# Row terms of a cross-attention kernel: from matmuls to spread columns and products on VectorE, with contexts normalised on ScalarE and a new order

## The edit

Row terms: GpSimd adds the high and low part of M's extra column (`columns_w`), and TensorE spreads each 128-row piece of it over all partitions by transposing the column broadcast to 128 x 128 (`spread_w`, four transposes for each modality, into `prod[2]` and `prod[3]`). VectorE multiplies each normalised text tile with the spread row and accumulates (`row_term`, eight instructions of 128 x 512). The eight matmuls, the 4-row eviction and the four small transposes are gone. Contexts are normalised by ScalarE as scale and bias; GpSimd computes the bias (`ctx_shift`). `evict_t(2)` and `evict_t(3)` go from VectorE to ScalarE. The loads and the lists of all engines are put in a new order.

```diff
-        u_banks, r_bank = (turn[3], prod[2]), prod[3]
+        u_banks, w_banks = (turn[3], prod[3]), (prod[2], prod[3])
...
             load_x(1)
+            load_biases()
             load_ctx(0)
-            load_ctx(1)
             load_qk(1, 0)
             load_qk(1, 1)
-            load_biases()
+            load_ctx(1)
+            load_qk(1, 3)
             load_qk(1, 2)
-            load_qk(1, 3)
             load_vo(0, 0)
+            load_vo(1, 0)
             load_vo(0, 1)
             load_fc()
-            load_vo(1, 0)
             load_vo(1, 1)
...
-                    pe.wait_ge(M_lo_done, DC + 3)
+                    pe.wait_ge(M_lo_done, 2 * DC)
                 for j in range(D2C):
                     last = mm(u_banks[m][:, j:j + 1], u_part[:, m, j * P:(j + 1) * P], ones[:, 0:1], True, True)
+                if m == 1:
+                    last = mm(u_banks[m][:, D2C:D2C + 2], ones[:], u_part[:, :, D2], True, True)
                 last.then_inc(u_full, 1)
...
-            def row_terms():
-
-                pe.wait_ge(M_lo_done, 2 * DC)
-                pe.wait_ge(query_products, 2 * DC)
+            def spread_w(m):
+
+                pe.wait_ge(w_cols, m + 1)
+                pe.wait_ge(ident_ready, 1)
+                if m == 0:
+                    pe.wait_ge(M_lo_done, DC + 3)
+                    pe.wait_ge(query_products, DC + 3)
+                else:
+                    pe.wait_ge(u_ready, 2)
+                    pe.wait_ge(r0_ready, 1)
                 for c in range(DC):
-                    for h, z in enumerate((z1T_hi, z1T_lo)):
-                        last = mm(r_bank[0:4, :], M[:, :, :, c, BK].rearrange("p h m -> p (h m)"), z[:, c, :],
-                                  c == 0 and h == 0, c == DC - 1 and h == 1)
-                last.then_inc(r_rows_full, 1)
-
-            def row_term_columns():
-
-                pe.wait_ge(r_rows_ready, 1)
-                pe.wait_ge(ident_ready, 1)
-                pe.wait_ge(u_sums, 6)
-                for n in range(TILES):
-                    nc.tensor.transpose(r_bank[:, 4 * n:4 * n + 4], r_rows[:, n * P:(n + 1) * P], ident[0:4, 0:4])
-                mm(r_bank[:, 4 * TILES:4 * TILES + 2], ones[:], u_part[:, :, D2], True, True).then_inc(r_full, 1)
+                    last = nc.tensor.transpose(w_banks[m][:, c * P:(c + 1) * P], w_col[:, m, c:c + 1].broadcast_to((P, P)), ident[:])
+                last.then_inc(w_spread, 1)
...
-                if k == 3:
-                    pe.wait_ge(r_ready, 1)
+                if m == 1:
+                    pe.wait_ge(r_parts, TILES * (b + 1))
...
             joined_weights(1, 3)
+            project_batch(0, 1)
             key_term(0)
-            project_batch(0, 1)
+            turn_z2(0)
             project_batch(1, 1)
-            turn_z2(0)
             turn_z2(1)
+            project(2)
+            spread_w(0)
+            project(3)
             turn_z2(2)
             turn_z2(3)
-            project(2)
             key_term(1)
-            row_terms()
             scores(0)
-            row_term_columns()
+            spread_w(1)
             scores(1)
-            project(3)
-            turn_probs(0)
             output_weights(0)
             scores(2)
-            turn_probs(1)
+            turn_probs(0)
             scores(3)
             output_weights(1)
+            turn_probs(1)
+            output_weights(2)
             turn_probs(2)
-            output_weights(2)
             output_weights(3)
             turn_probs(3)
...
+            def norm_ctx(m):
+                act.wait_ge(ctx_shift_done, m + 1)
+                for n in range(TILES):
+                    copy(z2[:, m, n, :], z2[:, m, n, :], scale=ctx_rstd[:, m, n:n + 1],
+                         bias=ctx_shift[:, m, n:n + 1]).then_inc(z2_ready, 1)
...
             bias_product(0, 1)
+            hi_z1(0, 0)
             bias_product(0, 2)
-            hi_z1(0, 0)
+            bias_product(0, 3)
             hi_z1(0, 1)
             hi_z1(0, 2)
             hi_z1(0, 3)
-            bias_product(0, 3)
             hi_M(0, 0)
             hi_M(0, 1)
             hi_M(0, 2)
...
             query_product(0, 1)
             query_product(0, 2)
             query_product(0, 3)
-            bias_product(1, 0)
-            bias_product(1, 1)
-            bias_product(1, 2)
             hi_z1(1, 0)
             hi_z1(1, 1)
             hi_z1(1, 2)
             hi_z1(1, 3)
+            norm_ctx(0)
             hi_M(1, 0)
             hi_M(1, 1)
             hi_M(1, 2)
+            hi_M(1, 3)
+            bias_product(1, 0)
+            bias_product(1, 1)
+            query_product(1, 0)
+            bias_product(1, 2)
             bias_product(1, 3)
-            hi_M(1, 3)
+            evict_z2(0)
+            query_product(1, 1)
+            evict_t(0)
+            hi_vo(0, 1)
+            query_product(1, 2)
+            evict_z2(1)
+            query_product(1, 3)
+            norm_ctx(1)
+            hi_vo(0, 2)
+            evict_t(1)
+            hi_vo(0, 0)
+            evict_z2(2)
+            hi_vo(1, 0)
             hi_vo(0, 3)
-            query_product(1, 0)
-            query_product(1, 1)
-            query_product(1, 2)
-            evict_t(0)
-            query_product(1, 3)
-            evict_z2(0)
+            evict_z2(3)
+            evict_t(2)
+            hi_vo(1, 2)
+            evict_t(3)
+            hi_vo(1, 1)
+            exp(0)
             hi_fc(0)
-            hi_vo(0, 0)
-            hi_vo(0, 1)
             hi_fc(1)
-            evict_z2(1)
-            evict_t(1)
-            hi_vo(1, 0)
-            evict_z2(2)
-            hi_vo(1, 1)
-            row_terms()
+            normalise(0)
+            hi_WA(0)
+            hi_fc(2)
             hi_vo(1, 3)
-            hi_vo(1, 2)
-            hi_vo(0, 2)
-            exp(0)
-            hi_fc(2)
-            normalise(0)
             exp(1)
-            evict_z2(3)
+            exp(2)
+            evict_probs(0)
             normalise(1)
-            evict_probs(0)
-            hi_fc(3)
-            hi_WA(0)
-            evict_probs(1)
-            exp(2)
             normalise(2)
             exp(3)
+            evict_probs(1)
+            hi_WA(1)
+            normalise(3)
+            hi_row(1)
+            hi_WA(2)
             evict_probs(2)
-            hi_WA(1)
-            hi_row(1)
-            normalise(3)
-            hi_WA(2)
+            hi_fc(3)
             hi_WA(3)
             evict_probs(3)
...
             def key_term(m):
                 dve.wait_ge(u_full, m + 1)
                 nc.vector.tensor_scalar(u_col[:, m, :], u_banks[m][:, 0:D2C], SCALE, None, ALU.mult).then_inc(u_ready, 1)
+                if m == 1:
+                    nc.vector.tensor_scalar(r0[:], u_banks[m][:, D2C:D2C + 2], SCALE, None, ALU.mult).then_inc(r0_ready, 1)
...
-            def row_terms():
-                dve.wait_ge(r_full, 1)
-                nc.vector.tensor_reduce(r_sum[:], r_bank[:, 0:4 * TILES].rearrange("p (n h m) -> p n m h", n=TILES, h=2),
-                                        AX_X, ALU.add).then_inc(r_parts, 1)
-                nc.vector.tensor_scalar(r0[:], r_bank[:, 4 * TILES:4 * TILES + 2], SCALE, None, ALU.mult).then_inc(r_parts, 1)
-                dve.wait_ge(r_parts, 2)
-                for m in (0, 1):
-                    nc.vector.tensor_scalar(r_sb[:, m, :], r_sum[:, :, m], r0[:, m:m + 1], None, ALU.add).then_inc(r_ready, 1)
+            def row_term(m, n):
+                dve.wait_ge(w_spread, m + 1)
+                dve.wait_ge(z1_ready, TILES)
+                if m + n:
+                    dve.wait_ge(r_parts, m * TILES + n)
+                nc.vector.scalar_tensor_tensor(r_prod[:], z1[:, n, :], 1.0, w_banks[m][:], ALU.mult, ALU.mult,
+                                               accum_out=r_sum[:, m, n:n + 1]).then_inc(r_parts, 1)
+
+            def row_terms(m):
+                dve.wait_ge(r0_ready, 1)
+                dve.wait_ge(r_parts, (m + 1) * TILES)
+                nc.vector.tensor_scalar(r_sb[:, m, :], r_sum[:, m, :], r0[:, m:m + 1], None, ALU.add).then_inc(r_ready, 1)
...
             constants()
-            scaled_gains()
             x_moments(0)
             norm_x(0)
             lo_z1(0, 0)
             lo_z1(0, 1)
+            scaled_gains()
             lo_z1(0, 2)
             lo_z1(0, 3)
-            x_moments(1)
             lo_M(0, 0)
             lo_M(0, 1)
             lo_M(0, 2)
             lo_M(0, 3)
+            x_moments(1)
+            ctx_moments(0)
             norm_x(1)
-            ctx_moments(0)
             ctx_moments(1)
             lo_z1(1, 0)
             lo_z1(1, 1)
             lo_z1(1, 2)
             lo_z1(1, 3)
-            norm_ctx(0)
-            norm_ctx(1)
-            key_term(0)
             lo_M(1, 0)
             lo_M(1, 1)
             lo_M(1, 2)
             output_row(0, 0)
+            key_term(0)
+            output_row(0, 1)
             lo_M(1, 3)
```

(94 more changed lines are left out.)

## The program it belongs to

```python
def _ln(x, g, b):
    mu = jnp.mean(x, axis=-1, keepdims=True)
    var = jnp.var(x, axis=-1, keepdims=True)
    return (x - mu) * jax.lax.rsqrt(var + 1e-5) * g + b

def _cma(x1, x2, ln1_g, ln1_b, ln2_g, ln2_b, Wq, bq, Wk, bk, Wv, bv, Wo, bo):
    scale = Wq.shape[1] ** (-0.5)
    x1n, x2n = _ln(x1, ln1_g, ln1_b), _ln(x2, ln2_g, ln2_b)
    q, k, v = x1n @ Wq + bq, x2n @ Wk + bk, x2n @ Wv + bv
    attn = softmax(einsum('bqe,bke->bqk', q, k) * scale, axis=-1)
    return einsum('bqk,bke->bqe', attn, v) @ Wo + bo

# text (16, 256, 512); audio, video (16, 256, 256); E = 512
out_a = _cma(text, audio, ...)      # modality m = 0
out_v = _cma(text, video, ...)      # modality m = 1
output = out_a + out_v + text
return _ln(output, ln_g, ln_b) @ fc_W + fc_b + output
```

## The kernel as it stood

| what | value |
|---|---|
| median of 3 runs | 99.08 us (98.37 to 99.66) |
| profiled execution, its own time | 99.14 us |
| its span, slowest core (core 3) | 97.3 us |
| spans and mean granted clock, cores 0 to 7 | 95.6, 96.0, 97.2, 97.3, 96.5, 97.0, 96.2, 96.2 us; 1.000, 1.000, 0.971, 0.971, 0.980, 0.980, 0.989, 0.989 |
| busy, slowest core | PE 95%, weight loads 80%, DVE 60%, ACT 50%, POOL 39% |
| the chain that ended last | PE 81%, DMA 11%, DVE 2%, SPq 2% |

### Profiler output for the unedited kernel

One profiled execution on the slowest core, in us unless ns is written; L12 is line 12 of the kernel. 1 busy time (PEld: TensorE's weight loads), 2 busy tenths in 40 slices (PEclk: granted clock), 3 DMA queues, 4 the chain that ended last, 5 costly groups with the idle time before them and its releaser, 6 DMA issues.

```text
span 97.3 us, 1430 instructions; the slowest of 8 cores (95.6 to 97.3 us)
## 1 busy us (share of the span) xinstructions
PE 92.4 (95%) x468; PEld 78.3 (80%) x468; DVE 58.5 (60%) x132; ACT 49.1 (50%) x100; POOL 37.7 (39%) x48
## 2 busy tenths in 40 slices
PE   5998996999999999999999999999999999999980
PEld 5986884988899985787788788888878887888870
DVE  1025659963959057789958999773226655853230
ACT  5022658237199799879946686354421343520000
POOL 6003043696031920610394605043970784650000
PEclk9999999998888888999999999999999999999999
DMA  1899999999998400000000000000000000002232
GB/s 18 254 249 306 293 311 356 339 267 329 345 306 323 194 16 0 7 0 0 0 0 0 0 0 0 0 0 7 0 0 0 0 0 3 0 8 107 108 147 69
DMA packets 4477, 10.62 MB, mean 109 GB/s; under 512 B 499, under 2 KB 755, under 8 KB 4470
## 3 DMA queue, kind: packets, MB, share of 16 engines
q1 hardware_dynamic: 4326, 10.51, 33.6%
q10 hardware_dynamic: 144, 0.02, 0.1%
HBM read 9.48 MB, written 1.05 MB: 108 GB/s over the span
## 4 chain that ended last, share of the span: by engine, by line
PE 81%; DMA 11%; DVE 2%; SPq 2%; issue 0%
PE turn L287 38%; PE prod L287 36%; DMA x_in<-in_x_dram 11%; SPq L228 2%; DVE x_bn L769 1%; PE prod L370 1%; PE turn L370 1%; PE turn L317 1%; PE turn L422 1%; PE prod L422 1%; PE prod L461 1%; PE turn L461 1%; DVE z L898 0%; SPq L231 0%; DVE M L744 0%
## 5 line engine op out<-in xcount | busy, mean ns | idle before, releaser
L287 PE MATMUL prod<-qk 128*128 128x258 f32 x64 | 16.3, 408 | 0.2 <-DMA qk<-in_qk_dram 0.2
L287 PEld LDWEIGHTS prod<-qk 128*128 128x128 f32 x64 | 12.8, 207 | 2.5 <-DMA qk<-in_qk_dram 0.7
L287 PE MATMUL turn<-z1T,M 128*128 128x256 f32 (+1 forms) x72 | 13.2, 341 | 0.8 <-DVE M L744 0.8
L287 PEld LDWEIGHTS turn<-z1T,M 128*128 128x128 f32 x72 | 11.1, 204 | 2.2 <-DVE M L744 1.2
L1008 POOL TENSOR_TENSOR vo_lo<-vo,vo_hi 128x770 fp32r<-128x770 f32 x4 | 7.9, 1978 | 12.5 <-DVE c_row L841 12.5
L1011 POOL TENSOR_TENSOR u_prod<-u_prod 128x514 f32<-128x514 f32 x6 | 7.1, 1187 | 11.5 <-ACT u_prod L545 11.2
L545 ACT ACTIVATE u_prod<-qk 128x257 f32<-128x257 f32 x8 | 4.0, 506 | 10.7 <-DMA qk<-in_qk_dram 7.8
L741 DVE TENSOR_TENSOR z1T<-turn,z1T 128x256 fp32r<-128x256 f32 (+1 forms) x10 | 4.2, 472 | 5.2 <-ACT z1T L545 5.2
L545 ACT ACTIVATE vo_hi<-vo 128x770 fp32r<-128x770 f32 x8 | 6.4, 837 | 0.0
L287 PE MATMUL turn<-ones 128*128 128x128 f32 x22 | 5.1, 428 | 1.1 <-DVE ones L902 1.1
L741 DVE TENSOR_TENSOR vo_lo<-vo,vo_hi 128x770 fp32r<-128x770 f32 x4 | 3.8, 955 | 3.7 <-ACT vo_hi L545 3.7
(11 more groups left out here) (134 smaller groups left out, 202.7 us busy)
## 6 DMA issues: line engine op xcount, KB each, us to landing
qk<-in_qk_dram SPq DMA_DIRECT2D x8, 385.0 KB, 11.6
vo<-in_vo_dram SPq DMA_DIRECT2D x4, 770.0 KB, 16.9
x_in<-in_x_dram SPq DMA_DIRECT2D x2, 512.0 KB, 8.2
fcW<-in_L_xattn_fc_W_dram SPq DMA_DIRECT2D x1, 1024.0 KB, 19.0
out_dram<-z SPq DMA_DIRECT2D x3, 256.0 KB, 2.1
z<-in_ctx_dram SPq DMA_DIRECT2D x1, 512.0 KB, 12.6
z<-in_fside_BxSxS_dram SPq DMA_DIRECT2D x1, 512.0 KB, 13.1
out_dram<-z SPq DMA_DIRECT2D x2, 128.0 KB, 1.8
```

The costliest lines, as they stand in the source:

```text
L287: return nc.tensor.matmul(out, l, r, start=start, stop=stop)
```

## Measured

New time over old: 0.9878, so faster.

The changed kernel took 97.84 us (median of 14 runs, 97.55 to 98.75), the kernel before 99.41 us (median of 14) beside it. The ratio is 0.9878 with a 95% interval of 0.9855 to 0.9901, so the change takes 0.99% to 1.45% off, about 1.2 us; the forecast was 1.6 us and 97.5 us. The two medians as they stand are 1.57 us apart; this text goes by the ratio and its interval. The profiled execution took 97.63 us.

A forecast was written before the change was run, and what follows sets the result against it. TensorE was taken to bound the kernel, busy without a break from about 20 us to the tail. The terms 1.1 + 0.3 + 0.2 = 1.6 us came off 99.1 us, giving 97.5 us, range 96.3 to 99.3.

The forecast's parts named there:

- the TensorE work that went away: TensorE row terms: matmuls 1.95 us and small transposes 0.41 us removed, eight transposes at most 1.22 us added; 1.1 us less.
- The wait ahead of the first products: TensorE's 0.84 us wait for M's low part goes, but a later third load piece makes it wait; 0.3 us counted.
- The small waits at the output weights: TensorE at the output weights: small waits may shrink by 0.2 us.
- VectorE comes just in time: VectorE ahead of the contexts: little slack with eight products, 6 us in all, but last pieces just before TensorE wants them.
- The strongest way to a loss: Products crowd VectorE; output weights' low parts and row sums come late; two or three 1 us waits, ending at 99.8 us.

The follow-up runs named there:

- Made to meet: Changed kernel with VectorE's `lo_vo(0, 0)` held until GpSimd, after writing a small tile, signals it is about to start its subtraction; ratio to the kernel before 1.0104.
- kept apart: Changed kernel with GpSimd's first subtraction of the second output weights starting only behind VectorE's low part; ratio to the kernel before 0.9875, median 96.71 us.

## Looking back

### Why the prediction came out right, and which of its steps did not

**What made the kernel faster.** It is the TensorE work that went away. The eight row-term matmuls (1.95 us) and the four small transposes with what stood behind them (0.59 us, of which the matmuls with the ones keep 0.22 us) gave way to eight spreading transposes of 0.87 us: 1.45 us less on an engine that is busy without a break from 20 us to the tail. With the row terms put back on TensorE, and all the rest of the change kept, the kernel took 1.0007 times the time before (0.9963 to 1.0050), where the changed kernel takes 0.9878 (0.9855 to 0.9901). From the first products of z1T (the normalised text) to the contexts (the products of the probabilities with the normalised context) TensorE then took 44.8 to 45.5 us on the eight cores; in the changed kernel at the same clock it took 43.0 to 43.2 us on the six cores that nothing disturbed. The prediction named this term first and put it at 1.1 us; it was too low by 0.3 us, because it took the transposes' overlapped length (1.22 us for eight) for their price from start to start.

**The wait ahead of the first products.** The prediction counted 0.3 us of 0.84 us for VectorE making M's low parts before the moments of the second text load. The size came out: on core 3 the first products of z1T began 0.69 us earlier, and 0.35 us of that was left at the third piece of the second modality's weights. The reason given did not: TensorE was to wait there for the load, and it did not wait. The lead shrank because TensorE worked from 21 to 24 us at a granted clock of 0.82 where it had 0.93 before. With only that order undone in the changed kernel, TensorE waited 1.0 to 1.7 us on every core, and the median core (over all cores and executions) ended 0.9 us later (94.7 us against 93.8 us), yet the kernel took 0.987 (0.981 to 0.993) of the time before, like the changed one, because single late cores set the time of both. Done alone in the kernel before, the new order made it slower, 1.0071 (1.0035 to 1.0107): VectorE's normalisation of the second text load then ran beside GpSimd's sums and took 2.73 us in place of 1.00 us, and TensorE lost 1.1 to 1.4 us later, waiting for ScalarE's first evicted context.

**The small waits at the output weights.** They were to shrink by 0.2 us, and did not. From start to start the four sets took 2.94, 2.98, 2.88 and 2.79 us before, and 2.99, 3.19, 2.89 and 2.89 us after, 0.37 us more in all. Other small pieces gave that back: from 23 us to the contexts core 3 gained 1.44 us, about the work taken away.

**VectorE comes just in time.** In the profiled execution of the measured runs this held: TensorE waited for no low part and no row sum from 20 us to the tail, on any core. The eight products took 0.68 us each, 5.5 us in all (6 us expected). But it holds only by a small margin, and only with the rest of the change. With the row-term swap alone in the old order, in the one place in VectorE's list that was tried for the products, the kernel took 1.0966 times the time: TensorE waited 3.1 us for probabilities and 2.6 us for low parts. With the context normalisation back on VectorE the gain was gone (1.0012, 0.9979 to 1.0046), for the most part because VectorE then met GpSimd on seven of eight cores; the eighth did not, and ended at least 1.2 us before the others. So the new order and the ScalarE normalisation gain nothing by themselves here, but without them the saved TensorE work was not had.

**The sum.** On core 3 the terms were 1.45 + 0.35 + 0 us in place of 1.1 + 0.3 + 0.2 us, and its contexts began 1.79 us earlier. The kernel gained less, 1.2 us by the ratio, through something that the prediction left out of its sum. That 1.6 us came so near is in part luck: a term too small, a gain that did not come and a loss that was not counted.

**Why the kernel gained less than core 3.** In the measured runs the granted clock is what the one profiled execution of each kernel shows; how much of the difference it makes was not measured. From the first products of z1T to the contexts TensorE of the changed kernel took 45.3 to 45.5 us on cores 0 to 3 (mean granted clock 0.967 to 0.970; 0.81 to 0.82 from 21 to 33 us on cores 0 and 3); in a later execution with the clock near 1.000 six of its cores took 43.0 to 43.2 us. In the profiled execution of the kernel before, cores 2 and 3 paid the same way (46.5 and 46.6 us at 0.971), but core 0 did not (44.9 us at 1.000). So the contexts began only 0.4 and 0.6 us earlier on cores 0 and 1, and 1.8 us earlier on core 3. No VectorE subtraction from 38 us on was held up in that execution (0.95 or 0.96 us on all eight cores).

In the later runs, with the clock near 1.000 for both kernels, it was another thing. There the median core ended 1.9 us earlier (93.8 us of span against 95.7 us), but the slowest of eight is what counts, and that gained nothing (96.4 us for both). VectorE and GpSimd each subtract a 128 x 770 tile at about 39 us. When VectorE starts 0.08 us behind GpSimd, its instruction takes 2.56 us in place of 0.95 us, and TensorE waits 1.5 us for it and 0.6 us for probabilities. Made to meet like this on nearly every core, the kernel took 1.0104 (1.0046 to 1.0163); kept apart there, 0.9875 (0.9819 to 0.9931). Where it happens on nearly every core the meeting costs up to 2.3%, more than the change gains. It is not the only loss: kept apart, single cores still met in a second place (a 128 x 2 addition of 1.83 us in place of 0.16 us) or had late loads, and the slowest core gained 0.95 us where the median core gained 1.75 us.

The strongest way to a loss that the prediction named, VectorE too late for the output weights' low parts, is this very wait; the price was about right (made to meet, 1.0% over the kernel before, where its 99.8 us is 0.7%), the trigger was not. It thought of VectorE's own work; what holds VectorE up is GpSimd.

**What stays open.** Why the granted clock of the changed kernel was 0.961 to 0.987 on all cores in the measured runs. In the one profiled execution of the kernel before that stands beside them it was 1.000 on cores 0 and 1, where TensorE had waited 2.7 and 2.4 us in all for loads and M's low part. Whether the denser start lowers the clock was not settled, as the later profiles of the kernel with those waits undone or left in had the full clock alike. The new order of the loads was not tried by itself. How often VectorE and GpSimd meet in an execution was seen only in the profiled ones.

### What to carry to other kernels

Work taken from the engine that is never idle is worth its start-to-start time, but only in an order that leaves the other engines room: measure the removal and the order together, and each undone alone. Moving one instruction of an engine can make a later one of it meet another engine's, so an experiment that changes an order needs its trace read before its ratio is believed: in three of the experiments here such a meeting, not aimed at, stood on seven or all of the eight cores. Read every core, not the slowest: a median core that gains twice what the kernel gains points to an event that strikes single cores, and a change that costs the median core 0.9 us can leave the kernel's time as it was.

### What the runs showed of the hardware

In these traces VectorE and GpSimd held each other up for a whole instruction. Of two float32 subtractions SBUF to SBUF of 128 x 770 that started within 0.08 us, the first kept its time (0.95 us on VectorE, 1.82 us on GpSimd), and the second took 2.56 us whichever engine it was on. VectorE's products that read one operand from PSUM ran at 0.68 us beside a running GpSimd subtraction. This agrees with the Trainium skill, SBUF — State Buffer, section Who interferes with whom: a VectorE instruction with two SBUF inputs contends with a GpSimd instruction that reads SBUF, and the later one waits until the first is done. Small instructions are hit as well: 128 x 2 in 1.83 us in place of 0.16 us, and a 128 x 4 addition in 1.52 us in place of 0.22 us. So is a VectorE instruction with one SBUF tensor and two values for each row: two normalisations of 128 x 512 took 2.73 us in place of 1.00 us beside two GpSimd sums of 128 x 514 that had started 0.07 us earlier.
